# Reworking the change-over from attention to experts in a fused attention and mixture-of-experts kernel

### What is the reference?

```python
x = x + xattn(layernorm(x), ctx, ctx, Wq, bq, Wk, bk, Wv, bv)   # (8, 512, 256), softmax over 1536 keys
h = layernorm(x).reshape(4096, 256)
aff = h @ centroids.T                       # (4096, 8)
e = argmax(aff, axis=1)                     # the expert of each token
xn = (h - mean(h)) * rsqrt(var(h) + eps) * ln_g[e] + ln_b[e]
y = h + relu(xn @ w1[e].T + b1[e]) @ w2[e].T + b2[e]
a = sigmoid(aff[e])
x = x + a * y + (1 - a) * h
```

### What does the change do?

Between the stages it reorders GpSimd's and ScalarE's last attention work, splits the last batch's residual and top expert into the first three tiles and the last one, and puts matrix products without use behind the last table product. The table starts at the value for "no token", so that its sum with the last batch's part is the list of ids, and the first gather reads the ids in place. In the second stage the last two tile bodies stand outside the loop and fetch nothing for missing tiles.

```diff
-NO_TOKEN = 2 * TOKENS
+NO_TOKEN = TOKENS
...
         def tiles(eng, body):
             body(0, 0)
-            with eng.Fori(0, (TILES - 1) // 2) as i:
+            with eng.Fori(0, (TILES - 3) // 2) as i:
                 body(2 * i + 1, 1)
                 body(2 * i + 2, 0)
+            body(TILES - 2, 1)
+            body(TILES - 1, 0)
+
+        def exists(j):
+            return not isinstance(j, int) or j < TILES
...
# sync: tile_body
-                    load_vec(j + 1, 1 - par)
-                    load_w(j + 2, par)
+                    if exists(j + 1):
+                        load_vec(j + 1, 1 - par)
+                    if exists(j + 2):
+                        load_w(j + 2, par)
...
# gpsimd
-            pool.memset(table[:], 0.0).then_inc(made, 1)
+            pool.memset(table[:], float(NO_TOKEN)).then_inc(made, 1)
-            pool.iota(tok_no[:], pattern=[[1, QT]], base=1, channel_multiplier=QT, **kw).then_inc(made, 1)
+            pool.iota(tok_no[:], pattern=[[1, QT]], base=-NO_TOKEN, channel_multiplier=QT, **kw).then_inc(made, 1)
...
                 ctx_lo(b + 1, 1 - par, 2)
+                if is_last(b):
+                    ctx_lo(b + 1, 1 - par, 3)
                 if later:
                     put_ids(b - 1)
-                ctx_lo(b + 1, 1 - par, 3)
+                if not is_last(b):
+                    ctx_lo(b + 1, 1 - par, 3)
...
             batches(pool, body)
-            residual(LAST, LAST % 2)
+            residual(LAST, LAST % 2, slice(0, QT - 1))
+            residual(LAST, LAST % 2, slice(QT - 1, QT))
...
-            first_ids(0, 0)
-            gather(0, 0, 0)
-            gather(0, 0, 1)
+            gather(0, 0, 0, ids)
+            gather(0, 0, 1, ids)
...
-                first_ids(j + 2, par)
-                gather(j + 2, par, 0)
-                gather(j + 2, par, 1)
+                if exists(j + 2):
+                    first_ids(j + 2, par)
+                    gather(j + 2, par, 0)
+                    gather(j + 2, par, 1)
...
# scalar: body, then behind batches; tile_body
+                if is_last(b):
+                    ctx_hi(b + 1, 1 - par, 3)
                 p_hi(b, 3, 0, ps_a)
...
-                else:
-                    ctx_hi(b + 1, 1 - par, 3)
...
-            gate(LAST)
+            act.wait_ge(last_step.sem, last_step.per + 2)
+            act.activation(ea[:], top[:, :, 0], ACT.Exp, scale=-1.0).then_inc(gate_exp, 1)
...
+                if not more:
+                    return
                 expert_x(j + 1, 1 - par)
...
# vector
+            def last_top(tiles, part):
+                s = last_step
+                s.begin(part)
+                u = slice(tiles[0], tiles[-1] + 1)
+                dve.wait_ge(aff_ps, LAST + part + 1)
+                s(dve, dve.tensor_copy(aff[:, u].rearrange("p t e -> p (t e)"),
+                                       aff_bank(LAST, tiles)[:, tiles[0] * E:(tiles[-1] + 1) * E]))
+                for t in tiles:
+                    ins = dve.max(top[:, t], aff[:, t])
+                s.count(ins)
+                dve.wait_ge(s.sem, s.per * part + s.n)
+                for t in tiles:
+                    ins = dve.max_index(top_i[:, t], top[:, t], aff[:, t])
+                s(dve, ins)
+                s(dve, dve.tensor_copy(top_f[:, u], top_i[:, u, 0]))
+                ins = dve.tensor_tensor(hot[:, u], iota_e[:, u], top_f[:, u, None].broadcast_to([P, len(tiles), E]),
+                                        ALU.is_equal)
+                s.count(ins)
...
-            for t in range(1, QT):
-                h_stats(LAST, t)
+            h_stats(LAST, 1)
+            h_stats(LAST, 2)
+            last_top(first_tiles, 0)
+            h_stats(LAST, 3)
             variance(2, LAST, LAST)
-            top_expert(LAST)
+            last_top(last_tile, 1)
             ln3_scale(LAST)
             read_ranks(LAST)
+            gates(LAST)
             ranks(LAST)
-            gates(LAST)
...
-            add_table(LAST)
-            dve.wait_ge(table_ok, B)
-            link(dve.tensor_scalar(empty, table[:], 0.0, float(NO_TOKEN), ALU.is_equal, ALU.mult))
-            dve.scalar_tensor_tensor(out=ids[:], in0=table[:], scalar=-1.0, in1=empty,
-                                     op0=ALU.add, op1=ALU.add).then_inc(ids_ok, 1)
+            dve.wait_ge(table_ps, B)
+            dve.wait_ge(table_ok, B - 1)
+            dve.tensor_tensor(ids[:], table[:], table_bank(LAST), ALU.add).then_inc(ids_ok, 1)
...
# tensor
+            def idle_matmuls(n):
+                for _ in range(n):
+                    pe.matmul(ps_b[:].rearrange("p (n q) -> p n q", q=P), ones[:],
+                              ones[:, None, :].broadcast_to([P, BANK // P, P]), start=True, stop=True)
+
             fill_table(LAST)
+            idle_matmuls(20)
...
             turn_rows(0, 0)
+            idle_matmuls(3)
...
-                turn_rows(j + 1, 1 - par)
+                if exists(j + 1):
+                    turn_rows(j + 1, 1 - par)
```

More of the change, by code:

```diff
@@ L191, in xattn_experts @@
         table = sb("table", [P, E * RANKS])
-        empty = ht[:, 0, 0:E * RANKS]
         ids = sb("ids", [P, E * RANKS], I32)
@@ L237, in xattn_experts, with aff_bank @@
         ps_h_last = ps_s[:, 1, 0:DC * P]
-        def aff_bank(b):
-            return ps_s[:, 2, 0:QT * E] if is_last(b) else ps_ma[:, 0:QT * E]
+        def aff_bank(b, tiles=range(QT)):
+            if not is_last(b):
+                return ps_ma[:, 0:QT * E]
+            return ps_s[:, 2, 0:QT * E] if tiles == first_tiles else ps_s[:, 1, DC * P:DC * P + QT * E]
         def table_bank(b):
@@ L268, in xattn_experts @@
         top_step = Steps(sem("top_step"), 5)
+        last_step = Steps(sem("last_step"), 5)
         rank_step = Steps(sem("rank_step"), 6)
@@ L303, in tiles, with last_of @@
             body(0, 0)
-            with eng.Fori(0, (TILES - 1) // 2) as i:
+            with eng.Fori(0, (TILES - 3) // 2) as i:
                 body(2 * i + 1, 1)
                 body(2 * i + 2, 0)
+            body(TILES - 2, 1)
+            body(TILES - 1, 0)
+        def exists(j):
+            return not isinstance(j, int) or j < TILES
+        def last_of(par):
+            return TILES - 1 - (TILES - 1 - par) % 2
         proj_bank = ps_mb, ps_ma, ps_a, ps_b, ps_mb, ps_ma
@@ L382, in _ @@
             last_rows = rows[LAST * S:].rearrange("(p t) w -> p t w", p=P)
-            sp.wait_ge(row_ok, B)
+            sp.wait_ge(row_ok, B + 1)
             sp.dma_start(last_rows[:, :, REST:], row_sb[:, :, REST:]).then_inc(rows_out, 16)
@@ L422, in load_vec @@
                 sp.dma_start(b2_all[par], b2[bass.ds(e, 1)].broadcast_to([P, D])).then_inc(vec_in[par], 16)
-            sp.wait_ge(aff_ps, B)
+            sp.wait_ge(aff_ps, B + 1)
             load_vec(0, 0)
@@ L448, in _ @@
                 for par in range(2):
-                    last = TILES + 1 - (TILES + 1 - par) % 2
-                    sp.wait_ge(loaded[par], w_value(last, par))
+                    sp.wait_ge(loaded[par], w_value(last_of(par), par))
         @block.gpsimd
@@ L496, in body, with residual @@
                 ctx_lo(b + 1, 1 - par, 2)
+                if is_last(b):
+                    ctx_lo(b + 1, 1 - par, 3)
                 if later:
                     put_ids(b - 1)
-                ctx_lo(b + 1, 1 - par, 3)
-            def residual(b, par):
-                pool.wait_ge(h_ok, QT * (b + 1))
+                if not is_last(b):
+                    ctx_lo(b + 1, 1 - par, 3)
+            def residual(b, par, ts=slice(0, QT)):
+                pool.wait_ge(h_ok, QT * b + ts.stop)
                 pool.wait_ge(rows_out, 16 * b)
-                pool.tensor_tensor(row_sb[:, :, REST:], x1[par][:], h_sb[:], ALU.add).then_inc(row_ok, 1)
+                pool.tensor_tensor(row_sb[:, ts, REST:], x1[par][:, ts], h_sb[:, ts], ALU.add).then_inc(row_ok, 1)
             def put_ids(b):
@@ L526, in first_ids @@
             def first_ids(j, par):
-                if isinstance(j, int) and j == 0:
-                    col = 0
-                else:
-                    col = pool.value_load(meta[0:1, 1, bass.ds(j, 1)], min_val=0, max_val=E * RANKS - HALVES)
+                col = pool.value_load(meta[0:1, 1, bass.ds(j, 1)], min_val=0, max_val=E * RANKS - HALVES)
                 settle(pool, settled)
@@ L536, in first_ids, with gather @@
                 pool.tensor_copy(tok[par][:], ids[:, bass.ds(col, HALVES)]).then_inc(tok_ok, 1)
-            def gather(j, par, k):
+            def gather(j, par, k, ids_of=None):
                 if some(2 * (j - 2) + k + 1):
                     pool.wait_ge(resid_ok, 2 * (j - 2) + k + 1)
-                pool.wait_ge(tok_ok, j + 1)
-                settle(pool, settled)
+                if ids_of is None:
+                    pool.wait_ge(tok_ok, j)
+                    ids_of = tok[par]
+                    settle(pool, settled)
                 pool.indirect_dma_start(
```

(28 more changed lines are left out.)

### What did one profiled run look like?

The page is one execution under the profiler, slowest core; times in us unless marked ns, Lnnn a source line. Parts: engine busy times, 40 slices in busy tenths (PEclk is TensorE's granted clock), DMA queues, the critical chain, the costliest instruction groups (busy, mean ns, idle before and its releaser), DMA issues. The chain is left out here.

```text
span 740.8 us, 15549 instructions
## 1 busy us (share of the span) xinstructions
PE 704.7 (95%) x4477; PEld 623.6 (84%) x4477; DVE 617.5 (83%) x1522; ACT 452.6 (61%) x787; POOL 259.8 (35%) x234
## 2 busy tenths in 40 slices
PE   8999999999999999999999827999999999999993
PEld 7888888888888888888888726999999999999992
DVE  6766987996888887879978873999999999999993
ACT  4544536445445445364455415898988889888982
POOL 2321313222323223123232321445454544445452
PEclk9999999999999999999999957999999999999997
DMA  5311113204103103123020137686877768786761
GB/s 192 143 58 58 47 40 120 80 1 143 57 0 142 57 23 122 57 78 119 2 114 1 58 94 264 177 276 191 278 228 243 241 234 248 230 279 189 226 187 56
DMA packets 35747, 99.14 MB, mean 134 GB/s; under 512 B 9595, under 2 KB 15101, under 8 KB 33664
## 3 DMA queue, kind: packets, MB, share of 16 engines
q1 hardware_dynamic: 29504, 86.09, 34.8%
q0 software_dynamic: 6208, 12.67, 5.4%
HBM read 90.83 MB, written 14.48 MB: 142 GB/s over the span
## 5 line engine op out<-in xcount | busy, mean ns | idle before, releaser
L543 POOL DMA_INDIRECT row_sb<-rows,tok x50 | 55.3, 1107 | 128.7 <-DVE xn L1226 68.9
L1302 PE MATMUL ps_pv<-v_hl,pt_hi 128*128 128x512 f32 x256 | 93.3, 398 | 0.7 <-DVE pt_lo L947 0.7
L657 ACT ACTIVATE probs<-ps_s,neg_max 128x1536 f32<-128x1536 f32 x32 | 49.4, 1544 | 67.4 <-DVE neg_max L942 67.4
L484 POOL TENSOR_TENSOR v_hl<-v_raw,v_hl 128x1024 fp32r<-128x1024 f32 x18 | 43.1, 2398 | 123.7 <-ACT v_hl L627 123.7
L1294 PE MATMUL ps_s<-xt_hi,k_hi 128*128 128x256 f32 x276 | 79.3, 287 | 2.3 <-DVE xt_lo L1216 2.3
L1295 PE MATMUL ps_s<-xt_lo,k_hi 128*128 128x256 f32 x276 | 79.2, 287 | 0.0
L1296 PE MATMUL ps_s<-xt_hi,k_lo 128*128 128x256 f32 x276 | 79.1, 287 | 0.0
L1257 DVE TENSOR_TENSOR v_hl<-x_both,v_hl 128x512 fp32r<-128x512 f32 x92 | 63.3, 688 | 17.9 <-ACT v_hl L810 17.9
L801 ACT ACTIVATE x_both<-ps_s,vec 128x256 f32<-128x256 f32 x138 | 57.4, 467 | 31.2 <-PE ps_s L1296 31.2
L665 ACT ACTIVATE pt_hi<-ps_a 128x512 fp32r<-128x512 f32 x63 | 37.5, 595 | 58.1 <-PE ps_a L1378 57.8
L930 DVE TENSOR_REDUCE mx<-ps_s 128x1 f32<-128x512 f32 x96 | 64.4, 684 | 8.7 <-PE ps_s L1296 7.7
(11 more groups left out here) (253 smaller groups left out, 2198.1 us busy)
## 6 DMA issues: line engine op xcount, KB each, us to landing
x<-in_keys_src SPq DMA_DIRECT2D x24, 512.0 KB, 5.0
k_raw<-in_keys_src SPq DMA_DIRECT2D x24, 512.0 KB, 5.0
v_raw<-in_vals_src SPq DMA_DIRECT2D x24, 512.0 KB, 7.0
k_raw<-in_keys_src SPq DMA_DIRECT2D x9, 1024.0 KB, 4.9
v_raw<-in_vals_src SPq DMA_DIRECT2D x9, 1024.0 KB, 4.9
rows<-row_sb SPq DMA_DIRECT2D x7, 1032.0 KB, 4.4
h_sb<-in_vals_src SPq DMA_DIRECT2D x12, 512.0 KB, 6.5
probs<-in_vals_src SPq DMA_DIRECT2D x12, 512.0 KB, 7.5
```

The costliest lines, as they stand in the source:

```text
L484: pool.tensor_tensor(*args, ALU.subtract).then_inc(ctx_lo_ok, 1)
L543: pool.indirect_dma_start(out=g[par][:, k, :], out_offset=None, in_=rows[:, :], in_offset=bass.IndirectOffsetOnAxis(ap=tok[par][:, k:k + 1 ...
L1302: return pe.matmul(bank[:], ahi, b_hl.rearrange("p n d -> p (n d)"), start=first, stop=last)
```

### How long did it take before?

| what | value |
|---|---|
| median time, 3 runs | 742.16 us |
| profiled execution, its own time | 742.51 us |
| its span in the trace | 740.8 us |
| TensorE busy | 704.7 us (95%) |
| VectorE busy | 617.5 us (83%) |
| ScalarE busy | 452.6 us (61%) |
| GpSimd busy | 259.8 us (35%) |
| TensorE busy from 430 to 445 us | 1.93 us, granted clock 0.50 |
| TensorE busy from 500 to 520 us | 20.00 us, granted clock 1.00 |
| second store of the last rows (L387) | issued at 434.44 us; a store of this kind landed 3.6 us after issue |

### What happened to the run time?

Run time went down by 0.5%.

The changed kernel takes 738.27 us (median of 12 runs, 736.21 to 740.37 us), beside 742.12 us for the kernel before on the same chip (12 runs). The ratio is 0.995, with a 95% interval of 0.9938 to 0.9962: 3.85 us less.

What follows compares the result with a forecast made beforehand. No engine is full; one chain from the last attention tile to the first expert tile bounds the kernel where the change acts. 2.7 + 1.5 = 4.2 us, from 742.16 to 738.0 us, range 736.0 to 740.0 us.

Steps and rivals of the forecast that it cites:

- The order of GpSimd's work: Between the stages: subtracting v_raw's low half before put_ids(LAST-1) shortens three layer-norm writes from 3.10 us; counted 1.5 us.
- The ids and the store of rows: Before the first gather: ids 1.2 to 1.6 us shorter, second store landing at 438.0 us; gather about 2.7 us earlier in all.
- So the 2.7 us pass on: Second stage: ScalarE waits for the first w1 fetch, issued only after the first gather lands, so the 2.7 us last.
- I count nothing for the idle matmuls: First tile of the second stage: idle matmuls raise TensorE's clock, but ScalarE sets the pace; counted nothing.
- The end: At the last scatters: without the missing tile's gather ahead of them and the next tile's transposes, counted 1.5 us.
- The way to a slower time: Residual parts and later put_ids hold VectorE's layer norm twice for 1.9 us, unlooped tile bodies stall: about 744.5 us.

### Why the time fell, and by the amount that it did

The kernel became 3.85 us faster, from 742.12 to 738.27 us, for two main reasons and against one loss. GpSimd's subtraction no longer holds VectorE's layer norm between the stages (2.0 us), and no gather for a missing tile stands before the last scatters (2.3 us). The shorter way to the ids adds 0.7 to 1.5 us. Some 1.9 us were lost to a gather that came late in the fourth tile. Each of the four is the difference between medians that one kernel showed with that part alone undone. They add up to 2.0 + 2.3 + 1.5 - 1.9 = 3.9 us, but that this comes so close to 3.85 us is chance: by the ratios to the kernel before on the same chip they are 2.0, 2.3, 1.1 and -2.3 us, 3.1 us in all, and each is uncertain by more than 1 us.

Between the two profiled executions the span fell by 3.8 us. The first gather came 2.92 us earlier and the first fetch of w1 behind it (the second tile's) gave 1.02 us more; the fourth tile took back 1.85 us and the tiles behind it 0.30 us; from TensorE's last product to the second scatter 1.68 us were won, and 0.33 us behind that. The forecast was 738.0 us, from 2.7 us at the head and 1.5 us at the end. That it came within 0.3 us of the result is in good part luck: the loss in the middle, which it did not have, was made up by a fetch that happened to come sooner and by an end that gave more than it counted.

**The order of GpSimd's work: right.** The prediction said that the three layer-norm writes were long because a GpSimd subtraction ran beside them, and counted 1.5 us for taking it away. The writes fell from 3.10 to 1.06 us. With the old order put back alone the first gather started 1.73 us later and the kernel took 740.29 us, 2.0 us more. put_ids (GpSimd's work on the table entries, now behind the subtraction) took back little: the variance write beside it took 0.46 us instead of 0.17 us. The Trainium skill says in "SBUF — State Buffer", section "Who interferes with whom", that GpSimd and a VectorE operation in a two-port mode (a tensor_scalar can enter one) contend for one port pair, and that whoever issues first has it for the whole instruction. The trace agrees: one layer-norm write lasted 2.45 us beside a GpSimd operation of 2.42 us, and 0.41 us without it.

**The ids and the store of rows: right.** The prediction put the first gather 2.7 us earlier, held by the second store of rows more than by the ids. It came 2.92 us earlier. With the old way to the ids put back alone (a second addition, a pass for empty places, a copied list) the ids came 0.87 us later and the gather 0.68 us. Most of what was saved there is hidden by the store, which landed at about 436.0 us while the ids were ready at 435.28 us. The kernel took 739.79 us with the old way, 1.5 us more, but 0.89 us of that stand in its trace as a slower first fetch of w1, so 0.7 us is the better figure.

**"So the 2.7 us pass on": this step failed.** The prediction had everything behind the first gather shift with it, since ScalarE waits for the first fetch of w1 and that fetch for the gather. Through the third tile more than that passed on: ScalarE took up the first w1 3.94 us earlier, 1.0 us of it because that fetch was taken up 4.94 us after its issue instead of 5.97 us. Nothing here explains that; over all kernels run it lay between 4.94 and 5.97 us. Then the fourth tile gave back 1.85 us (from 3.94 us ahead to 2.09 us), and the last tile was 1.75 us ahead. TensorE waited 1.69 us for a gather whose packets stood on the DMA engines beside SyncE's fetches of b2 and of weights. With those fetches issued only when the gather had landed, the wait was gone and the kernel took 735.73 us, 2.5 us less. A shift at the head of the stage thus reaches its end only if no transfer in between changes its place.

**"I count nothing for the idle matmuls": nearly right on the first tiles, wrong on the kernel.** The prediction said that ScalarE sets the pace there. The idle products brought the second tile 0.56 us forward, but the third only 0.28 us: in every trace the third tile started 16.74 to 16.76 us after ScalarE took up the first w1. But without the idle products the kernel took 736.39 us, 1.9 us less. With the same number of products, 8 columns wide instead of 512, it took 738.92 us. What they cost is thus not time on TensorE: 23 products more in the instruction list move the point at which the next block of instructions is fetched. In the kernel before and in the one without idle products that fetch stood beside the issue of b2, which then took 1.29 and 1.12 us instead of 0.33 us, and the gather got through first. With the products it came 1.7 us ahead of the gather's second half (1.5 to 1.9 us in four more kernels with the products), and the issue took 0.33 us. That the instruction fetch lengthens the issue is read from this and not shown by itself. The Trainium skill says in "Runtime: NRT & Kernel Launch", section "Instruction fetch mechanics", that instructions come in 16 KiB blocks over DMA and that crossing a block is mostly hidden. The trace agrees on the size (0.02 MB in one packet); the crossing was hidden on TensorE, but SyncE's issue beside it was 0.8 to 1.0 us longer.

**The end: right in kind, too small.** The prediction counted 1.5 us for the gather before the last scatters and the next tile's transposes together. From the last product to the second scatter the time fell from 3.58 to 1.90 us, which is 1.7 us, and with the end put back alone the kernel took 740.56 us, 2.3 us more. The transposes, which the prediction counted in, gave next to nothing: from the last tile's own transposes to the last product it took 18.14 us with them and 18.09 us without.

**The way to a slower time did not come.** The prediction feared that the residual in two parts and the later put_ids would hold VectorE twice for 1.9 us, and that the two tile bodies outside the loop would start with a stall. The residual's first part ran from 421.62 to 423.44 us, beside operations of VectorE that kept their length (0.48 us before and after for each half of the attention's residual). Splitting it even took a hold away: the last variance write ran beside the whole residual before the change (427.06 to 429.41 us) and beside nothing after it. First the kernel before, then the changed one:

```profile
428.53 0.91 DVE L840 TENSOR_SCALAR ve<-mv 128x4 f32<-128x4 f32 x1
```

```profile
428.29 0.17 DVE L857 TENSOR_SCALAR ve<-mv 128x4 f32<-128x4 f32 x1
```

The bodies outside the loop did not stall: the transposes of the last three tiles stood 11.89 and 11.80 us apart, 11.88 and 11.81 us in the kernel before.

### What carries over to other kernels?

A shift of a few microseconds at the head of a pipelined stage is worth its size only if nothing in the stage depends on which transfer comes first; look for the gather with the least slack, and order the large fetches behind it with a wait rather than by luck. When VectorE's operations grow to the length of a GpSimd operation beside them, try to move the GpSimd operation: here three writes fell by 2.04 us, and the kernel by 2.0 us. Filler work on TensorE isn't free because the engine is idle: measure the kernel without it.

### What did the runs show of the hardware that was not expected?

- Forty-odd instructions more on TensorE (23 products, each with its weight load) moved the time of the whole kernel by 1.9 us (738.27 us with them, 736.39 us without), and, as far as the traces tell, through the place of one 16 KB instruction fetch.
- A gather's second half that was issued at 473.45 us landed 7.1 us later, beside a 128 KB broadcast fetch issued 0.5 us after it and weight fetches 1.9 us after it. Without idle products, where the issue of the broadcast fetch took 0.8 us longer and the weight fetches followed that much later, it was in when TensorE came to it 5.5 us after its issue (473.73 to 479.21 us).
- The idle products raised the granted clock to 1.00 (2.4 GHz) from 440 to 445 us (0.50 without them). TensorE was busy for 2.15 us of these 5 us, the last 1.65 us before the first tile without work, and from 445 to 450 us the clock was 0.66 on average (0.57 without them). The first tile's products began at 0.41 us each, as long as without idle products.
- With narrow idle products the wait in the fourth tile cost more than its own 1.8 us. TensorE was busy for 0.75 of the 2.00 us from 480 us on, then the clock fell, and the next tile took 13.52 us from transposes to transposes (481.25 to 494.77 us) instead of 11.91 us in the changed kernel, where TensorE was busy for 1.20 of those 2.00 us and kept its clock. The windows view of the kernel with narrow products, 480 to 482 and 482 to 485 us (us; busy time and instructions of each engine; granted clock; DMA share, GB/s):

```profile
480.00:482.00 2.00, 0.75 (x5) 0.68 (x6) 1.76 (x5) 1.06 (x4) 0.10 (x1) 1.00 1.02 414
482.00:485.00 3.00, 3.00 (x12) 2.56 (x12) 1.97 (x3) 3.00 (x5) 1.07 (x1) 0.58 1.01 391
```
